# Padding stores moved from ScalarE's queue into SyncE's stream of tile loads, in attention with a mixture of experts

**Trace summary.** The page is one execution under the profiler, slowest core; times in us unless marked ns, Lnnn a source line. Parts: engine busy times, 40 slices in busy tenths (PEclk is TensorE's granted clock), DMA queues, the critical chain, the costliest instruction groups (busy, mean ns, idle before and its releaser), DMA issues.

```text
span 674.6 us, 16770 instructions
## 1 busy us (share of the span) xinstructions
PE 623.8 (92%) x5543; PEld 347.6 (52%) x5543; DVE 561.6 (83%) x1358; ACT 463.6 (69%) x915; POOL 339.2 (50%) x659
## 2 busy tenths in 40 slices
PE   7979999999999999999999999999879899999960
PEld 3445433433435433344443353543238799999960
DVE  8866899999999998999999999999837885555585
ACT  1532488788778787777868877878757577666646
POOL 5963222432355368627247835436842477775540
PEclk9975799999999999999999999999988999999995
DMA  8897045701101101210210210100046699898936
GB/s 289 282 311 250 19 162 137 195 34 57 35 24 58 56 14 32 81 56 4 62 51 27 82 60 14 57 3 18 31 110 185 174 275 282 242 264 258 318 140 187
DMA packets 60037, 83.19 MB, mean 123 GB/s; under 512 B 9250, under 2 KB 38312, under 8 KB 59952
## 3 DMA queue, kind: packets, MB, share of 16 engines
q1 hardware_dynamic: 54480, 73.04, 35.7%
q0 software_dynamic: 4320, 8.53, 3.5%
q10 hardware_dynamic: 1152, 0.54, 0.3%
HBM read 55.37 MB, written 26.77 MB: 122 GB/s over the span
## 4 chain that ended last, share of the span: by engine, by line
PE 57%; DVE 32%; issue 3%; DMA 3%; ACT 2%; SPq 2%; POOL 1%; ACTq 0%; POOLq 0%; DVEq 0%
DVE mx L1284 22%; PE banks L810 13%; PE banks L760 9%; PE banks L879 7%; PE banks L868 7%; PE banks L790 6%; PE banks L702 4%; PE banks L755 3%; PE banks L717 2%; PE banks L819 2%; PE banks L848 2%; DMA region<-pairs 1%; PE banks L888 1%; DMA results<-region,dest 1%; DVE attn L1298 1%
## 5 line engine op out<-in xcount | busy, mean ns | idle before, releaser
L1284 DVE TENSOR_REDUCE mx<-banks 128x1 f32<-128x512 f32 (+3 forms) x640 | 363.1, 630 | 27.2 <-PE banks L760 23.4
L926 ACT ACTIVATE region<-banks 128x1024 f32<-128x1024 f32 (+3 forms) x256 | 206.3, 841 | 55.3 <-PE banks L790 47.0
L760 PE MATMUL banks<-region 64*128 64x512 bf16 (+3 forms) x768 | 184.2, 336 | 2.2 <-DVE mx L1284 1.2
L790 PE MATMUL banks<-region 64*128 64x512 bf16 (+3 forms) x768 | 154.5, 329 | 1.8 <-ACT region L926 0.9
L810 PE MATMUL banks<-region 128*32 128x512 f32 (+3 forms) x1024 | 112.1, 510 | 0.4 <-ACT ot L936 0.4
L926 ACT ACTIVATE cs_sb<-banks 128x1024 f32<-128x1024 f32 (+2 forms) x128 | 92.9, 760 | 25.4 <-PE banks L790 23.3
L1577 POOL DMA_INDIRECT results<-region,dest x71 | 70.3, 990 | 69.0 <-DVE region L1425 57.6
L1568 POOL TENSOR_SCALAR_AFFINE_SELECT region<-region 128x256 f32<-128x256 f32 x160 | 63.1, 408 | 61.3 <-ACT region L926 60.2
L760 PEld LDWEIGHTS banks<-region 64*128 64x128 bf16 x768 | 60.6, 96 | 56.9 <-DVE mx L1284 47.5
L755 PE MATMUL banks<-mask_sb,half_sb 64*128 64x128 bf16 (+1 forms) x384 | 83.3, 246 | 6.6 <-DVE mask_sb L1096 3.4
L1568 POOL TENSOR_SCALAR_AFFINE_SELECT cs_sb<-cs_sb 128x256 f32<-128x256 f32 x96 | 38.3, 407 | 96.3 <-ACT cs_sb L926 95.1
(11 more groups left out here) (204 smaller groups left out, 717.6 us busy)
## 6 DMA issues: line engine op xcount, KB each, us to landing
w1e<-in_w SPq DMA_DIRECT2D x71, 322.0 KB
region<-stack_q SPq DMA_DIRECT2D x64, 112.0 KB
region<-stack_k SPq DMA_DIRECT2D x32, 224.0 KB
region<-pairs SPq DMA_DIRECT2D x71, 66.0 KB
stack_q<-x_sb SPq DMA_DIRECT2D x8, 384.0 KB, 3.3
stack_k<-x_sb SPq DMA_DIRECT2D x8, 384.0 KB, 4.0
region<-results SPq DMA_DIRECT2D x6, 512.0 KB, 6.4
stack_q<-x_sb SPq DMA_DIRECT2D x8, 256.0 KB, 3.6
```

Source lines behind the costliest of these rows:

```text
L760: last = mm(ring[:, bank, m * n:(m + 1) * n], qst[rows, v % NG, sb_ // 4, slot_, sb_ % 4 * P:(sb_ % 4 + 1) * P], kst[rows, v % NG, slot_, ...
L790: last = mm(score[:, slot_, par, 0:n], kst[rows, u % NG, slot_, j * P:(j + 1) * P], qst[rows, u % NG, c, slot_, s0 - c * CH:s0 - c * CH + ...
L926: nc.scalar.activation(probs[i % 6][:, :, 0:n], score[:, i % 2, :, 0:n], ACT.Exp, scale=SCALE).then_inc(exp_done, 1)
L1284: read(v.tensor_reduce(dst, src, AX.X, ALU.max, negate=True))
```

**Old kernel.**

| what | value |
|---|---|
| median time of 3 runs | 676.35 us (674.47 to 676.9) |
| time of the profiled execution | 676.35 us |
| its span | 674.6 us |
| busy over the span: TensorE, VectorE, ScalarE, GpSimd | 92%, 83%, 69%, 50% |
| expert phase | from about 500 to 655 us |
| stretch 550 to 560 us: TensorE, VectorE, ScalarE, GpSimd busy | 10.00, 7.22, 7.08, 7.56 us |
| the same stretch: DMA engines busy, moved | 0.97, 277 GB/s |
| granted TensorE clock, 520 to 640 us | 1.00 |
| pad stores on ScalarE's queue | 8, from 537.6 to 563.5 us |
| outputs of two tiles that follow each other (VectorE) | at 544.55 and 546.45 us |
| SyncE waiting for an output of VectorE, whole span | 14.4 us, 17 times |

**Reference program.**

```python
# causal attention with 16 heads of size 8, rotary positions
Q, K, V = proj(W_Q), proj(W_K), proj(W_V)
Q, K = rope(Q), rope(K)
a = softmax(where(causal, Q @ K.T / sqrt(8), -inf)) @ V
x = layernorm(x + a @ W_O.T)
# mixture of 8 experts, the best 2 of each token, hidden size 512
p = softmax(x @ Wg + bg)
sel = p * top2_mask(p)
sel = sel / (sel.sum(-1) + 1e-8)
h = gelu(einsum('bsf,efh->bseh', x, W1) + b1)
y = einsum('bseh,ehf->bsef', h, W2) + b2
x = layernorm(x + einsum('bsef,bse->bsf', y, sel))
```

**Modification.** The eight pad stores and the wait ahead of them leave ScalarE's queue. SyncE now issues them: it loads tiles 0 to 15 as before (`PADS = 2 * TL`), waits for the pad rows, and then issues, for each of the next eight tiles, its two loads and behind them one pad store. The wait ahead of the late tiles counts the pad stores on the semaphore `spare_in`. The four parts of the late plan are put in steps 8, 9, 10 and 11, where they were in steps 8, 11, 14 and 17.

```diff
+PADS = 2 * TL
...
     for i in range(4):
-        plan.setdefault(first + 3 * i, []).append((("TB", i), None))
-    for i in range(E):
-        plan.setdefault(first + 1 + 2 * i, []).append((("PD", i), None))
+        plan.setdefault(first + i, []).append((("TB", i), None))
     done = max(plan)
-    assert done < EARLY - TL - 2
+    assert first + TL <= PADS < EARLY - TL and done < EARLY - TL + 2
...
             sp.wait_ge(tiles_ready, 1)
             sp.wait_ge(pv_done, NB * (NU - 1))
-            for t in range(EARLY):
+            for t in range(PADS):
                 load_pairs(t // TL, t % TL)
 
+            sp.wait_ge(pad_ready, 1)
+            for e_ in range(E):
+                load_pairs(PADS // TL, e_)
+                row = sp.value_load(pad_row[0:1, e_:e_ + 1], min_val=0, max_val=(E * CAPT - 1) * P)
+                sp.dma_start(pairs[bass.ds(row, P), :], pad[:, :]).then_inc(spare_in, 16)
+
+            for t in range(PADS + TL, EARLY):
+                load_pairs(t // TL, t % TL)
+
             sp.wait_ge(tiles_ready, 2)
-            sp.wait_ge(spare_in, 16)
-            sp.wait_ge(pads_out, 16 * E)
+            sp.wait_ge(spare_in, 16 * (1 + E))
             sp.wait_ge(pairs_out, 16 * 2 * NT)
             for t in range(EARLY, NTILE):
                 load_pairs(t // TL, t % TL)
...
-                elif e[0] == "PD":
-
-                    if e[1] == 0:
-                        act.wait_ge(pad_ready, 1)
-                    row = act.value_load(pad_row[0:1, e[1]:e[1] + 1], min_val=0, max_val=(E * CAPT - 1) * P)
-                    nc.scalar.dma_start(pairs[bass.ds(row, P), :], pad[:, :]).then_inc(pads_out, 16)
```

More of the change, by code:

```diff
@@ L490, in build @@
         pad_ready = sem("pad_ready")
-        pads_out = sem("pads_out")
         tiles_ready = sem("tiles_ready")
```

**Outcome.** New time over old: 1.0121, so slower.

The kernel with the change took 684.77 us (median of 6 runs, 682.59 to 687.91) against 676.48 us before: +8.3 us, a ratio of 1.0121 with a 95% interval from 1.0096 to 1.0147. It is slower, by twice what was forecast. Its profiled execution took 683.33 us, with a span of 681.6 us.

What follows compares the result with a forecast made beforehand. TensorE was taken as the bound to the end of the expert phase. A 3.8 us load stall, partly overlapping a plan slip of some 2 us, made 4.2 us: 676.35 + 4.2 = 680.5 us, range 676 to 685.

Steps and rivals of the forecast that it cites:

- Main cause: Expert phase, SyncE's queue: eight pad stores beside loads of 1.72 us a tile, against TensorE's 1.90, delay the loads; 3.8 us stall.
- No gain on ScalarE's side: Expert phase: ScalarE was busy some 70% and held nobody up, so taking eight pad stores off its queue gains nothing.
- the size of the stall: TensorE waiting for loads, spread over tiles 20 to 24: about 3.8 us, with 4.2 us in all.
- The load of tile 16: SyncE's queue: the wait for the pad rows puts this load off by about 1.2 us, to some 537.5.
- 8 x 2.77 = 22.2: SyncE's time from tile 16's load to tile 24's: eight times 1.72 us of loads plus 1.05 us for a pad store.
- The landing: Tile 24's load: 4.0 us from issue to landing, taken from a 384 KB transfer, so it lands near 564.3.
- The packed plan: VectorE, four late-plan parts in successive steps: outputs slip some 2 us near tiles 12 to 14, overlapping the first stall.
- The other side: Pad store about 0.6 us on SyncE, loads landing within 3 us: prefetch swallows all, 676.5 us; chance of within 0.5%: 0.36.

**Why the prediction was right in its main mechanism and too small by half.**

- **Main cause, right.** The prediction said that SyncE has hardly any room: the two loads of a tile take it 1.72 us, TensorE uses a tile in 1.90 us, and eight pad stores would use up the prefetch (the lead of the loads on TensorE). That is what costs nearly all of the 8.3 us. With the pad stores moved to SyncE and the plan left in its old steps the kernel took 684.42 us, with the whole change 684.77, before 676.35 to 676.48. With the stores left on ScalarE's queue but as much of SyncE's time spent on reading values it took 683.17 us. The Trainium skill says in "DMA: Bandwidth & Descriptors", section "Issuing engines are not separate DMA queues", that initiating DMAs on several engines only saves the issuing sequencer's time, which it calls usually small beside the DMA. The first half agrees with these runs; here that time, 1.1 us for each pad store, was the whole matter.
- **No gain on ScalarE's side: a small miss.** The prediction said that ScalarE held nobody up. From 540 to 580 us that is so, as TensorE was busy all the time. But the trace of the kernel before has one pause ahead of that. ScalarE's queue was held by the wait for the pad rows and by the first pad store, issued at 537.64, and TensorE waited 1.11 us for ScalarE's next copy:

```profile
538.45 1.16 PE L879 MATMUL banks<-region,w1e 128*128 128x128 f32 x8 [1.11 <-ACT region L976]
```

With the pad stores on SyncE and the plan in its old steps this pause is gone and tile 16 is transposed 0.76 us sooner after tile 15's load than before. It does not show in the kernel with the whole change, whose packed plan holds TensorE up at the same place. In the traces the gain is there, but small, and it goes against the loss.
- **The step that failed: the size of the stall.** The forecast was 3.8 us of waiting for loads up to tile 24, none behind it, and 4.2 us in all. The medians moved by 8.3 us, and in the traces the time from the issue of tile 15's load to tile 65's transpose, TensorE's first work on a tile, by 8.6. Three terms make up the difference, and the third, which the prediction put at nothing, is the largest.
  - The load of tile 16 came 1.25 us late by SyncE's wait for the pad rows, as forecast (1.2). From there to the load of tile 24 SyncE needed 25.06 us, where I took 8 x 2.77 = 22.2. The undisturbed period was close (2.83 us), but some issues were long or late; one DMA issue took 1.74 us instead of 0.33. So tile 24's load fell back not by 8.0 but by 560.37 + 2.19 - 551.75 = 10.8 us (2.19 us is how much earlier this execution reached tile 15's load).
  - The landing was quicker than assumed: tile 24 was transposed 2.67 us after its rows were asked for, where 4.0 us had been taken from a larger transfer elsewhere in the kernel. So this too long term hid, by luck, about half of the error in the first: at tile 24 TensorE was 563.63 + 2.19 - 560.41 = 5.4 us late, against 3.8 forecast.
  - The stall did not end at tile 24, though the loads were again issued 1.73 us apart: another 3.2 us were lost up to tile 34. Tile 25 landed at 566.34, 3.65 us after its rows were asked for, and was transposed at 566.38; that made TensorE 6.3 us late. The rest, 2.35 us, was lost behind tiles that did land in time for their transposes, but only 0.05 to 0.88 us ahead (the tiles 25, 26, 29, 31 and 33). TensorE's instruction queue waits for a tile's load and then reads, from memory, the expert number that the next product needs. That product began 0.87 to 1.02 us after the read began. After tile 25 the read began at 566.38 and the product at 567.25, and the step took 2.76 us instead of 1.90. In the kernel before, every tile from 16 to 36 landed at least 1.2 us ahead and each step took 1.90 us. The prediction counted only the wait for the load and left out the read behind it. The same times stand in the traces of the other three kernels whose loads landed just in time (with all or four of the pad stores on SyncE, or only their time); no kernel was run without the read. 5.4 + 0.85 + 2.35 = 8.6 us.
- **The packed plan, right.** About 2 us were forecast for the four parts of the plan in successive steps of VectorE, mostly hidden under the stall of the loads. Alone they cost 2.0 us in the trace (678.57 us against 676.35). Beside the pad stores they mostly hid: with them 684.77 us, without them 684.42, though the runs' spread of some 3 us leaves the exact share open.
- **The other side, wrong.** The strongest case against was a pad store at 0.6 us and loads landing within 3 us, which would have left 676.5 us. The landing was within 3 us at tile 24 (2.60), but the store cost 1.1 us, as it needs the read of a value besides the DMA.

**What to carry to other kernels.**

A queue that issues loads for a tensor-bound pipeline has a budget of its own: add up the spacing of its issues for one tile, reads of addresses included, and set it against the time of a tile. With 1.72 of 1.90 us taken, each added store costs its full issue time once the prefetch is spent (from four stores on SyncE to eight the loss in the traces grew by 4.4 us, 1.1 each), so leave it on an engine with room even if the bytes are few (ScalarE's queue here, though the first store there cost TensorE a pause of 1.1 us). Count the lead from the landing of a load, not from its issue: here 8 us of lead were 1.2 to 5.9 us to spare. And do not count a stall as over when the last delayed load is issued: look for what stands behind the wait in the same instruction queue, such as the read of an address, as a load that lands just in time leaves that in the open.

**What the runs showed of the hardware that was not expected.**

- A DMA whose address is read from memory cost SyncE 1.10 us from the load ahead (550.78 to 551.88), of which 0.77 us lie between the end of that load's issue and the start of the store's; the issue itself is 0.35 us. The Trainium skill gives in "DMA: Bandwidth & Descriptors", section "Latency and other measured facts", a floor of about 600 ns for a `tensor_load`. In this trace the load instruction itself took 0.27 us (at 551.16), which is less, and the measured time decides; with the register steps that follow it the whole read takes 0.57 us (551.16 to 551.73).
- Where loads land just in time, TensorE runs steps of about 2.75 us where 1.90 is its pace, with a gap ahead of the second product and all its matmuls at full clock. The waits of the kernel with the pad stores alone, TensorE from 540 to 575 us, put most of it down to no other engine:

```profile
PE banks L874 <- issue: 3.5, 7, 0.6
PE banks L894 <- DMA region<-pairs: 0.8, 2, 0.4
```

Seven gaps of half a microsecond stand ahead of L874, the product that begins with the read of a tile's expert number; only 0.8 us are put down to the load itself. The records of TensorE's queue show why. At pace, the read begins 1.13 us ahead of the tile's transpose and 1.23 us ahead of the product, and costs nothing. When the wait for the load ends late, the read begins 0.04 us after the landing, and the product 0.85 to 1.02 us after that, however long ago its own data were ready. This also makes up the time lost between the tiles 27 and 34 of the kernel after.
